# Moving the float32 side tasks of an attention block behind its values, and transposing the maxima as float32r products

## The chip, the cores and the metric

One Trainium2 chip, one core. The metric is the device time of one execution in microseconds (us), over several runs of the same kernel.

## The reference

One block of a gated cross-attention layer, then a mixture of experts, all in float32: 8 batches of 256 queries, 512 keys, width 128, 16 heads of 8, 16 experts of width 256 with the best 4 weighted.

```python
q = Q @ Wq.T + bq;  k = K @ Wk.T + bk;  v = V @ Wv.T + bv        # 16 heads of 8
scores = einsum('bqhd,bkhd->bhqk', q, k) / sqrt(8)
scores = where(mask, scores, -inf)                                # the mask is all ones
attn = softmax(scores);  out = einsum('bhqk,bkhd->bqhd', attn, v) @ Wo.T + bo
x = x + tanh(g_xattn[0]) * mha(layernorm(x), ctx, ctx)
probs = softmax(h @ router_w + router_b);  topw, topi = top_k(probs, 4);  topw /= sum(topw)
x = x + tanh(g_ffn[0]) * sum_e combine[:, e] * (gelu(h @ w1[e] + b1[e]) @ w2[e] + b2[e])   # h = layernorm(x)
```

## The kernel before

Each engine has its own instruction list, written by hand, and semaphores tie the lists together. Nothing reorders them: a line's place in the list is its place in time on that engine.

Attention is a loop over 8 batches of 8 **blocks** (`BLOCKS`), k = 0 to 63. A **quad** of heads (`HG` = 4) and one half of the queries make one row of scores. The softmax works on transposed scores, keys on partitions, so that the values product needs no transposes; for that the row maxima of the plain scores must be known first. So the scores are computed twice:

- `scores(s)` on TensorE: four products into four PSUM banks (`sc`, L1039). `row_max(s)` on VectorE reduces them (L728). There is one set of these banks, so `scores(s + 1)` waits for `row_max(s)`. They run `LEAD` = 5 ahead of the block.
- After every fourth row, `minus_max(m)` on VectorE writes the negated maxima in a high and a low part (`neg_m`, L738 and L740), task `max_t` (`transpose_max`, L1011) transposes them on TensorE into a bank, and `shift(m)` on VectorE (L747) adds them to the stacked queries, giving `q_shift`.
- `scores_t(u)` on TensorE (L1055): a **unit**, two products of keys by `q_shift` into one bank; four units in a block. ScalarE takes each with an exponential (L565).
- `values` on TensorE (L1069): exponentials by values, sixteen products in a block; ScalarE copies the result (`heads_copy`, L573).

Beside these, every block has room for one task whose result ScalarE takes (`for_act`: xn_t, k, q, attn_t, x1_t, v) and one whose result VectorE takes (`for_dve`: heads_t0 and heads_t1, L977, taken by `normalise`; max_t; wo, L989, taken by `residual` and `x1_statistics`; logits, L1004, taken by `logits_out`). `passing(b, kk)` says which: in a full batch block 0 has xn_t; 1 k and heads_t0; 2 q and heads_t1; 3 attn_t and max_t; 4 x1_t; 5 wo; 6 logits; 7 v and max_t. Units and tasks share three banks in turn, in the order of the list `ORDER`: whatever takes a bank waits until what stood three places earlier has been taken out (`next_bank`, `taken`).

In batch 0 VectorE also computes the statistics of most of x in block 1, and in batch 7 the first half of the router in block 5. After attention the experts run: products of two halves (`hidden`, `output`), gelu on ScalarE, weights on VectorE.

Of the kernel before, what the change touches and what calls it, by code (L numbers as in the profile page):

```python
# [19 lines left out]
P = 128  # L20
# [12 lines left out]
LEAD = 5  # L33
# [27 lines left out]
def build(nc, t):  # L61

    ctx = ExitStack()
    with ctx:
        def sb(name, shape, dt=F32):
            return ctx.enter_context(nc.sbuf_tensor(name, shape, dt))
# [9 lines left out]
        gates = rows[:, E + NEXP:]  # L76
        ident = sb("ident", [P, P])
        ident_b = sb("ident_b", [P, P], BF16)
        notfirst = sb("notfirst", [P, TT * NEXP])
        rw = sb("rw", [P, NEXP])  # L80
        b1 = sb("b1", [P, NEXP, MT])
# [24 lines left out]
        mask_sum = sb("mask_sum", [P, 1])  # L106
        all_kept = sb("all_kept", [1, 1], I32)
        maxes = sb("maxes", [P, 2, QT, G, HG])
        neg_m = sb("neg_m", [P, 2, QT, P])
        out_g = sb("out_g", [P, G, NQ])  # L110
        dead = sb("dead", [P, 3, QT])
        inv = sb("inv", [P, 2, H])
# [38 lines left out]
        def passing(b, kk):  # L151

            for_act = {0: ("xn_t", b + 2), 1: ("k", b + 2), 2: ("q", b + 2), 3: ("attn_t", b - 1), 4: ("x1_t", b - 2),
                       7: ("v", b + 1)}
            for_dve = {1: ("heads_t0", b - 1), 2: ("heads_t1", b - 1), 3: ("max_t", 2 * b + 1), 5: ("wo", b - 1),
                       6: ("logits", b - 2), 7: ("max_t", 2 * b + 2)}
            if b == 0:
                for_act = {1: ("k", 2), 5: ("xn_t", 2), 6: ("q", 2), 7: ("v", 1)}
            if b == B - 1:
                for_act[7] = ("x1_t", B - 2)  # L160
            found = []
            for task, at in (for_act.get(kk, ("", -1)), for_dve.get(kk, ("", -1))):
                found.append((task, at) if 0 <= at < (HALVES if task == "max_t" else B) else None)
            return found
# [2 lines left out]
        ORDER = [("max_t", 0)]  # L167
        for k in range(B * BLOCKS):
            for_act, for_dve = passing(k // BLOCKS, k % BLOCKS)
            ORDER += [("unit", HG * k), ("unit", HG * k + 1), for_dve, ("unit", HG * k + 2), ("unit", HG * k + 3), for_act]  # L170
        ORDER = [item for item in ORDER if item]
        place = {item: n for n, item in enumerate(ORDER)}

# [494 lines left out]
        def _(dve):  # L668
# [43 lines left out]
            def q_lo_half(b):  # L712
                dve.wait_ge(qhi_ok, b + 1)
                dve.scalar_tensor_tensor(out=q_lo[:, :], in0=bank_of("q", b)[:, 0:NQ], scalar=cols[:, 0:1],
                                         in1=q_hi[:, :].bitcast(F32), op0=ALU.add, op1=ALU.subtract).then_inc(qlo_ok, 1)
# [14 lines left out]
            def minus_max(m):  # L730

                dve.wait_ge(max_done, 4 * (m + 1))
                if m >= 2:
                    dve.wait_ge(mt_full, m - 1)
                top = maxes[:, m // 2 % 2, :, 2 * (m % 2):2 * (m % 2) + 2, :]
                col = neg_m[:, m % 2, :, :].rearrange("p q (i r) -> p q i r", r=R)[:, :, :, 0:4].rearrange(
                    "p q i (g s) -> p q g i s", s=2)
                dve.tensor_scalar(col[:, :, :, :, 0].bitcast(F32R), top, -1.0, None, ALU.mult).then_inc(negm_hi, 1)  # L738
                dve.wait_ge(negm_hi, m + 1)
                dve.tensor_tensor(col[:, :, :, :, 1], top, col[:, :, :, :, 0], ALU.add).then_inc(negm_ok, 1)  # L740

            def shift(m):

                dve.wait_ge(mt_full, m + 1)
                if m >= 2:
                    dve.wait_ge(st_full, 16 * (m - 1))
                dve.tensor_tensor(q_shift[:, m % 2, :, :], bank_of("max_t", m)[:, 0:NQ].unsqueeze(1).to_broadcast([P, 2, NQ]),  # L747
                                  q_stack[:, m // 2 % 2, 2 * (m % 2):2 * (m % 2) + 2, :].bitcast(F32), ALU.add).then_inc(
                    qshift_ok, 1)
# [81 lines left out]
            k_lo_half(0)  # L831
            dve.memset(minus_kept[:, :], -KEPT).then_inc(minus_ok, 1)
            dve.memset(ones[:, :], 1.0).then_inc(minus_ok, 1)
            dve.memset(neg_m[:, :, :, :], 0.0).then_inc(minus_ok, 1)
            dve.tensor_copy(bv_wide[:, :], cols[:, 3:4].to_broadcast([P, P])).then_inc(bv_ok, 1)
            dve.wait_ge(ld_ident, 16)
            dve.tensor_copy(ident_b[:, :], ident[:, :]).then_inc(ident_ok, 1)
            q_lo_half(0)
            k_lo_half(1)
            dve.wait_ge(bvo_full, 1)  # L840
# [10 lines left out]
                row_max(n)  # L851
            minus_max(0)
            shift(0)
            for k in range(B * BLOCKS):
                b, kk = k // BLOCKS, k % BLOCKS
                n = k + LEAD - 1
                if n < B * BLOCKS:
                    row_max(n)
                    if n % 4 == 3:
                        minus_max(n // 4)  # L860
                task, at = passing(b, kk)[1] or ("", 0)
                if task.startswith("heads_t"):
                    normalise(at, int(task[-1]))
                if task == "max_t":
                    shift(at)
                if task == "wo":
                    residual(at)
                    x1_statistics(at, 0)
                    if b == B - 1:
                        for step in range(1, 4):  # L870
                            x1_statistics(at, step)
                if task == "logits":
                    logits_out(at)
                if 0 < b < B - 1 and kk == 5:
                    x1_statistics(b - 1, 1)
                    x1_statistics(b - 1, 2)
                if 0 < b < B - 1 and kk == 6:
                    x1_statistics(b - 1, 3)
                if b == 0 and kk == 1:
                    dve.wait_ge(ld_x, 16)  # L880
                    x_statistics(slice(2 * QT, TT), 4 * QT + 11)
                if b == B - 1 and kk == 5:
                    router(0)
# [53 lines left out]
        def _(pe):  # L937
# [36 lines left out]
            def transpose_heads(b, q, bank):  # L974
                pe.wait_ge(heads_out, b * G + G)
                for g in range(G):
                    last = pe.transpose(bank[:, g * P:(g + 1) * P], out_g[:, g, q * P:(q + 1) * P], ident[:, :])  # L977
                last.then_inc(ht_full, 1)
# [29 lines left out]
            def transpose_max(m, bank):  # L1008
                pe.wait_ge(negm_ok, m + 1)
                for q in range(QT):  # L1010
                    last = pe.transpose(bank[:, q * P:(q + 1) * P], neg_m[:, m % 2, q, :], ident[:, :])  # L1011
                last.then_inc(mt_full, 1)

            def transpose_weights(half, out):
# [45 lines left out]
            def values(n, kt):  # L1060
# [7 lines left out]
                for i in range(HG):  # L1068
# [2 lines left out]
                last.then_inc(pv_done, 1)  # L1071

            tasks = {"xn_t": transpose_xn, "k": project_k, "q": project_q, "v": project_v, "attn_t": transpose_attn,
                     "x1_t": transpose_x1, "max_t": transpose_max, "wo": project_o, "logits": route}

            def attention(masked):
                for n in range(LEAD - 1):
                    scores(n, masked)
                transpose_max(0, next_bank("max_t", 0))
                scores(LEAD - 1, masked)  # L1080
                for k in range(B * BLOCKS):
                    for_act, for_dve = passing(k // BLOCKS, k % BLOCKS)
                    scores_t(HG * k, masked)
                    scores_t(HG * k + 1, masked)
                    if for_dve:
                        name, at = for_dve
                        if for_dve == ("logits", 0):
                            pe.wait_ge(ld_c, 64)
                        if name.startswith("heads_t"):
                            transpose_heads(at, int(name[-1]), next_bank(name, at))  # L1090
                        else:
                            tasks[name](at, next_bank(name, at))
                    if k + LEAD < B * BLOCKS:
                        scores(k + LEAD, masked)
                    scores_t(HG * k + 2, masked)
                    scores_t(HG * k + 3, masked)
                    if k % 2:
                        values(k // 2, 0)
                        values(k // 2, 1)
                    elif k:  # L1100
                        values(k // 2 - 1, 2)
                        values(k // 2 - 1, 3)
                    if for_act:
                        tasks[for_act[0]](for_act[1], next_bank(*for_act))
                pe.wait_ge(max_done, B * BLOCKS)
                transpose_weights(0, [banks[:, 2, :], banks[:, 3, :]])

# [13 lines left out]
            pe.wait_ge(sum_ok, 1)  # L1121
            pe.wait_ge(minus_ok, 2)
            pe.matmul(banks[0:1, 7, 0:1], mask_sum[:, :], ones[:, :], start=True, stop=True).then_inc(flag_full, 1)
            pe.wait_ge(ident_ok, 1)
            pe.wait_ge(klo_ok, 2)
            pe.wait_ge(qlo_ok, 2)
            pe.wait_ge(tgbo_ok, 1)
# [128 lines left out]
```

## Time and profile before

| | us |
|---|---|
| median of 3 runs | 503.26 |
| lowest, highest | 503.13, 507.21 |
| the profiled execution | 505.53 |
| its span, first to last instruction | 503.4 |
| TensorE busy | 434.7 (86%) |
| VectorE busy | 380.7 (76%) |
| ScalarE busy | 319.2 (63%) |
| GpSimd busy | 168.7 (34%) |

The profiled execution is one run; its span leaves out what lies before the first and after the last instruction. PE is TensorE, DVE is VectorE, ACT is ScalarE, POOL is GpSimd. A busy TensorE is not TensorE at its peak: each product is counted with the time that it takes to drain, though the next may have begun. A float32 product is listed as two.

### The profile page before, as it was taken

What the parts mean: (1) busy time and instruction counts of PE and PEld (TensorE: products, weight loads), DVE (VectorE), ACT (ScalarE), POOL (GpSimd) and SP (SyncE); (2) the same over time, 40 slices, a digit from 0 to 9 for tenths busy, and PEclk for the clock granted to TensorE, in tenths of its full rate; (3) what the DMA queues carried; (4) which work ended last, traced back from release to release, by engine and by line L of the source; (5) the groups of instructions that cost most, each with busy time, mean ns of one, the idle gap of its engine ahead of it and who ended that gap; (6) DMA issues with size and microseconds to landing.
All of it is one profiled execution on the core that took longest, in us unless ns stands there. A gap on an engine that the chain in (4) does not pass through costs nothing.

```text
span 503.4 us, 8046 instructions
## 1 busy us (share of the span) xinstructions
PE 434.7 (86%) x2908; PEld 300.7 (60%) x2908; DVE 380.7 (76%) x460; ACT 319.2 (63%) x481; POOL 168.7 (34%) x267
## 2 busy tenths in 40 slices
PE   4328799899998999999898685699999999999994
PEld 2104465565555555656565454478777777777783
DVE  6278776867777776788772463849999999999985
ACT  2404676667776776767677265447777777777772
POOL 6311254426465263650413234202233322222200
PEclk9655999999999999999999598789999999999999
DMA  7696334534444362331200050042323232433202
GB/s 249 192 249 149 105 83 115 165 81 136 107 114 128 85 177 65 103 99 37 69 0 3 4 169 0 18 156 83 106 104 106 104 105 104 151 137 131 85 1 86
DMA packets 34472, 52.37 MB, mean 104 GB/s; under 512 B 9104, under 2 KB 20768, under 8 KB 32704
## 3 DMA queue, kind: packets, MB, share of 16 engines
q1 hardware_dynamic: 33040, 51.04, 33.2%
q10 hardware_dynamic: 1392, 0.80, 0.6%
q8 instruction: 25, 0.41, 0.3%
q14 instruction: 15, 0.12, 0.1%
HBM read 41.20 MB, written 11.40 MB: 104 GB/s over the span
## 4 chain that ended last, share of the span: by engine, by line
DVE 45%; PE 41%; issue 7%; ACT 3%; POOL 2%; DMA 1%; DVEq 1%; ACTq 0%; POOLq 0%
DVE k_pad L895 14%; DVE maxes L728 13%; DVE probs L891 9%; PE banks L1055 9%; PE banks L1069 8%; PE banks L1039 5%; PE banks L1150 4%; PE banks L977 2%; PE banks L970 2%; PE banks L1011 1%; PE banks L1137 1%; PE banks L1139 1%; PE banks L1138 1%; PE banks L989 1%; PE banks L966 1%
## 5 line engine op out<-in xcount | busy, mean ns | idle before, releaser
L565 ACT ACTIVATE probs<-banks 128x512 f32<-128x512 f32 x256 | 137.7, 598 | 66.8 <-PE banks L1055 65.8
L728 DVE TENSOR_REDUCE maxes<-banks 128x4 f32<-128x2048 f32 x64 | 146.3, 2286 | 23.2 <-PE banks L1039 23.1
L1055 PE MATMUL banks<-q_shift,k_pad 128*128 128x256 f32 x512 | 100.4, 319 | 6.2 <-DVE logits L771 6.1
L1150 PE MATMUL banks<-k_pad,w_hi 128*128 128x512 f32 x256 | 93.7, 408 | 9.8 <-DVE k_pad L895 9.0
L891 DVE TENSOR_TENSOR probs<-probs,v_one 128x1024 f32<-128x1024 f32 x64 | 81.2, 1269 | 18.0 <-ACT probs L635 8.1
L1055 PEld LDWEIGHTS banks<-q_shift,k_pad 128*128 128x128 f32 x512 | 72.5, 195 | 36.1 <-issue 17.9
L895 DVE TENSOR_TENSOR k_pad<-probs,k_pad 128x1024 fp32r<-128x1024 f32 x63 | 89.3, 1418 | 0.8 <-ACT k_pad L641 0.7
L635 ACT ACTIVATE probs<-banks,b 128x1024 f32<-128x1024 f32 x64 | 71.6, 1118 | 28.1 <-PE banks L1139 28.1
L641 ACT ACTIVATE k_pad<-probs 128x1024 fp32r<-128x1024 f32 x64 | 67.9, 1061 | 25.6 <-PE banks L1150 21.2
L1069 PE MATMUL banks<-probs,v_one 128*32 128x256 f32 x1024 | 70.2, 393 | 0.0
L1150 PEld LDWEIGHTS banks<-k_pad,w_hi 128*128 128x128 f32 x256 | 48.8, 190 | 26.8 <-DVE k_pad L895 14.3
L458 POOL TENSOR_SCALAR w_hi<-w_raw 128x512 fp32r<-128x512 f32 x16 | 17.4, 1085 | 110.0 <-DMA w_raw<-in_experts 78.5
L1137 PE MATMUL banks<-h_lo,w_hi 128*128 128x512 f32 x128 | 52.0, 406 | 0.0
L1138 PE MATMUL banks<-h_hi,w_lo 128*128 128x512 f32 x128 | 51.8, 405 | 0.0
L1139 PE MATMUL banks<-h_hi,w_hi 128*128 128x512 f32 x128 | 51.8, 405 | 0.0
L1150 PE MATMUL banks<-k_pad,w_lo 128*128 128x512 f32 x128 | 51.1, 399 | 0.0
L1039 PE MATMUL banks<-k_pad,q_stack 32*128 32x512 f32 x256 | 34.4, 526 | 17.8 <-DVE maxes L728 15.5
L1069 PEld LDWEIGHTS banks<-probs,v_one 128*32 128x32 f32 x1024 | 27.1, 110 | 20.6 <-issue 1.3
L460 POOL TENSOR_TENSOR w_lo<-w_raw,w_hi 128x512 fp32r<-128x512 f32 x16 | 31.0, 1937 | 1.3
L1039 PEld LDWEIGHTS banks<-k_pad,q_stack 32*128 32x128 f32 x256 | 13.1, 192 | 29.2 <-DVE maxes L728 16.6
L1137 PEld LDWEIGHTS banks<-h_lo,w_hi 128*128 128x128 f32 x128 | 24.8, 194 | 6.7 <-issue 0.8
L1138 PEld LDWEIGHTS banks<-h_hi,w_lo 128*128 128x128 f32 x128 | 24.9, 195 | 6.0
(126 smaller groups left out, 412.9 us busy)
## 6 DMA issues: line engine op xcount, KB each, us to landing
v_one<-expert_weights SPq DMA_DIRECT2D x12, 1024.0 KB, 4.7
k_pad<-k_rows SPq DMA_DIRECT2D x128, 64.0 KB, 2.0
k_rows<-k_hi SPq DMA_DIRECT2D x16, 256.0 KB, 3.1
q_stack<-q_rows SPq DMA_DIRECT2D x32, 128.0 KB, 2.8
w_raw<-in_experts SPq DMA_DIRECT2D x16, 256.0 KB, 4.8
v_one<-expert_weights SPq DMA_DIRECT2D x8, 512.0 KB, 5.1
ctx_t<-in_ctx_t SPq DMA_DIRECT2D x8, 256.0 KB, 2.9
k_rows<-k_lo SPq DMA_DIRECT2D x8, 256.0 KB, 3.0
```

Of the source, the lines that this page charges most:

```text
L565: act.activation(probs[:, kt:kt + 2, i, :], bank_of("unit", u).rearrange("p (k q) -> p k q", k=2), ACT.Exp, scale=SCALE).then_inc(exp_done, 1)
L635: act.activation(gel[k % 2], hid[k % 2].rearrange("p a c -> p (a c)"), ACT.Gelu, bias=b1[:, e, k % 2:k % 2 + 1]).then_inc(gelu_ok, 1)
L641: act.activation(g_hi[:, v % 2, :], gw[v % 2], ACT.Copy).then_inc(g_hi_ok, 1)
L728: dve.tensor_reduce(maxes[:, b % 2, qt, g, :], sc, AX_X, ALU.max).then_inc(max_done, 1)
L891: dve.tensor_tensor(gw[k % 2], gel[k % 2], weights, ALU.mult).then_inc(gw_ok, 1)
L895: dve.tensor_tensor(g_lo[:, v % 2, :], gw[v % 2], g_hi[:, v % 2, :].bitcast(F32), ALU.subtract).then_inc(g_lo_ok, 1)
L1039: last = pe.matmul(sc[:, i, :], q_stack[tile, b % 2, g, qt * P:(qt + 1) * P], k_pad[s // 2 % KBUFS][tile, i, :], start=not masked, stop=True)
L1055: last = pe.matmul(bank[:, s * NQ:(s + 1) * NQ], k_pad[u // 8 % KBUFS][:, i, (kt + s) * P:(kt + s + 1) * P], q_shift[:, u // 16 % 2, g % 2 ...
L1069: last = pe.matmul(ov[R * i:R * (i + 1), :], v_one[:, b % 2, kt, HG * i + g, :], probs[:, kt, i, :], start=kt == 0, stop=kt == KT - 1)
L1137: pe.matmul(hid[k % 2][:, c, :], w_hi[:, n, w], h_lo[:, h], start=True, stop=False)
L1138: pe.matmul(hid[k % 2][:, c, :], w_lo[:, n, w], h_hi[:, h], start=False, stop=False)
L1150: last = pe.matmul(out, wt[:, n, w], gt[:, k % 2, g], start=False, stop=True, skip_group_check=True)
```

## The change

On TensorE heads_t, wo and logits move from between the block's two pairs of units to the end of the block, behind `values` and the `for_act` task. max_t keeps its place. `ORDER` says the same for the banks. On VectorE `row_max` in block k is now that of row k + 5 instead of k + 4 (the first of them goes ahead of the loop), so each VectorE step of a task stands one row of maxima later; `shift` moves ahead of the block's `row_max`. `neg_m` becomes float32r, and max_t is a float32r product with an identity of that type (one more copy on VectorE at the start) instead of a float32 transpose.

```diff
@@ ORDER
             for_act, for_dve = passing(k // BLOCKS, k % BLOCKS)
-            ORDER += [("unit", HG * k), ("unit", HG * k + 1), for_dve, ("unit", HG * k + 2), ("unit", HG * k + 3), for_act]
+            is_max = for_dve is not None and for_dve[0] == "max_t"
+            ORDER += [("unit", HG * k), ("unit", HG * k + 1), for_dve if is_max else None, ("unit", HG * k + 2),
+                      ("unit", HG * k + 3), for_act, None if is_max else for_dve]
@@ minus_max
-                dve.tensor_scalar(col[:, :, :, :, 0].bitcast(F32R), top, -1.0, None, ALU.mult).then_inc(negm_hi, 1)
+                dve.tensor_scalar(col[:, :, :, :, 0], top, -1.0, None, ALU.mult).then_inc(negm_hi, 1)
                 dve.wait_ge(negm_hi, m + 1)
-                dve.tensor_tensor(col[:, :, :, :, 1], top, col[:, :, :, :, 0], ALU.add).then_inc(negm_ok, 1)
+                dve.tensor_tensor(col[:, :, :, :, 1], top, col[:, :, :, :, 0].bitcast(F32), ALU.add).then_inc(negm_ok, 1)
@@ VectorE, start
             dve.tensor_copy(ident_b[:, :], ident[:, :]).then_inc(ident_ok, 1)
+            dve.tensor_copy(ident_r[:, :], ident[:, :]).then_inc(ident_ok, 1)
...
@@ VectorE, the loop
             minus_max(0)
             shift(0)
+            row_max(LEAD - 1)
             for k in range(B * BLOCKS):
                 b, kk = k // BLOCKS, k % BLOCKS
-                n = k + LEAD - 1
+                task, at = passing(b, kk)[1] or ("", 0)
+                if task == "max_t":
+                    shift(at)
+                n = k + LEAD
                 if n < B * BLOCKS:
                     row_max(n)
                     if n % 4 == 3:
                         minus_max(n // 4)
-                task, at = passing(b, kk)[1] or ("", 0)
                 if task.startswith("heads_t"):
                     normalise(at, int(task[-1]))
-                if task == "max_t":
-                    shift(at)
@@ transpose_max
                 pe.wait_ge(negm_ok, m + 1)
                 for q in range(QT):
-                    last = pe.transpose(bank[:, q * P:(q + 1) * P], neg_m[:, m % 2, q, :], ident[:, :])
+                    last = pe.matmul(bank[:, q * P:(q + 1) * P], neg_m[:, m % 2, q, :], ident_r[:, :], start=True, stop=True)
@@ TensorE, the loop
                     scores_t(HG * k, masked)
                     scores_t(HG * k + 1, masked)
-                    if for_dve:
-                        name, at = for_dve
-                        if for_dve == ("logits", 0):
-                            pe.wait_ge(ld_c, 64)
-                        if name.startswith("heads_t"):
-                            transpose_heads(at, int(name[-1]), next_bank(name, at))
-                        else:
-                            tasks[name](at, next_bank(name, at))
+                    if name == "max_t":
+                        transpose_max(at, next_bank(name, at))
                     if k + LEAD < B * BLOCKS:
                         scores(k + LEAD, masked)
...
                     if for_act:
                         tasks[for_act[0]](for_act[1], next_bank(*for_act))
+                    if for_dve == ("logits", 0):
+                        pe.wait_ge(ld_c, 64)
+                    if name.startswith("heads_t"):
+                        transpose_heads(at, int(name[-1]), next_bank(name, at))
+                    elif name in ("wo", "logits"):
+                        tasks[name](at, next_bank(name, at))
```

TensorE in a full batch, from the second pair of units of block 1 to the scores of block 3. k is L966, q L962, heads_t L977 (copies of the heads times the identity), max_t L1011, scores L1039, units L1055, values L1069. Before:

```order
L1055 MATMUL banks<-q_shift,k_pad 128x256 x4
L1069 MATMUL banks<-probs,v_one 32x256 x8
L966 MATMUL banks<-ctx_t,wqkvo 128x512
L1055 MATMUL banks<-q_shift,k_pad 128x256 x4
L977 MATMUL banks<-ident,out_g 128x128 x4
L1039 MATMUL banks<-k_pad,q_stack 128x512 x4
L1055 MATMUL banks<-q_shift,k_pad 128x256 x4
L1069 MATMUL banks<-probs,v_one 32x256 x8
L962 MATMUL banks<-xn_t,wqkvo 128x256
L1055 MATMUL banks<-q_shift,k_pad 128x256 x4
L1011 MATMUL banks<-ident,neg_m 128x128 x2
L1039 MATMUL banks<-k_pad,q_stack 128x512 x4
```

The same stretch now, where lines are numbered five higher, up to max_t of block 3:

```order
L1060 MATMUL banks<-q_shift,k_pad 128x256 x4
L1074 MATMUL banks<-probs,v_one 32x256 x8
L971 MATMUL banks<-ctx_t,wqkvo 128x512
L982 MATMUL banks<-ident,out_g 128x128 x4
L1060 MATMUL banks<-q_shift,k_pad 128x256 x4
L1044 MATMUL banks<-k_pad,q_stack 128x512 x4
L1060 MATMUL banks<-q_shift,k_pad 128x256 x4
L1074 MATMUL banks<-probs,v_one 32x256 x8
L967 MATMUL banks<-xn_t,wqkvo 128x256
L982 MATMUL banks<-ident,out_g 128x128 x4
L1060 MATMUL banks<-q_shift,k_pad 128x256 x4
L1016 MATMUL banks<-ident_r,neg_m 128x128 x2
```

Both heads_t have gone behind k and q, and two units now stand between heads_t1 and max_t.

VectorE beside it, from normalise of heads_t0 (the reciprocal) to the maxima behind the shift. Before:

```order
L754 RECIPROCAL inv<-banks 128x16
L756 TENSOR_TENSOR attn<-banks,inv 128x4x4x8
L728 TENSOR_REDUCE maxes<-banks 128x4
L754 RECIPROCAL inv<-banks 128x16
L756 TENSOR_TENSOR attn<-banks,inv 128x4x4x8
L728 TENSOR_REDUCE maxes<-banks 128x4
L738 TENSOR_SCALAR neg_m<-maxes 128x2x2x4
L740 TENSOR_TENSOR neg_m<-maxes,neg_m 128x2x2x4
L747 TENSOR_TENSOR q_shift<-banks,q_stack 128x512
L728 TENSOR_REDUCE maxes<-banks 128x4 x2
```

Now, where lines are numbered three higher, with the maxima ahead of it:

```order
L731 TENSOR_REDUCE maxes<-banks 128x4 x3
L757 RECIPROCAL inv<-banks 128x16
L759 TENSOR_TENSOR attn<-banks,inv 128x4x4x8
L731 TENSOR_REDUCE maxes<-banks 128x4
L741 TENSOR_SCALAR neg_m<-maxes 128x2x2x4
L743 TENSOR_TENSOR neg_m<-maxes,neg_m 128x2x2x4
L757 RECIPROCAL inv<-banks 128x16
L759 TENSOR_TENSOR attn<-banks,inv 128x4x4x8
L750 TENSOR_TENSOR q_shift<-banks,q_stack 128x512
L731 TENSOR_REDUCE maxes<-banks 128x4 x3
```

One more row of maxima stands ahead of each normalise, and the second one has come between the negated maxima and the shift.

TensorE from the first units of block 5 to max_t of block 7, with wo (L989) and logits (L1004). Before:

```order
L1055 MATMUL banks<-q_shift,k_pad 128x256 x4
L989 MATMUL banks<-wqkvo,attn_t 128x128 x2
L1039 MATMUL banks<-k_pad,q_stack 128x512 x4
L1055 MATMUL banks<-q_shift,k_pad 128x256 x4
L1069 MATMUL banks<-probs,v_one 32x256 x8
L1055 MATMUL banks<-q_shift,k_pad 128x256 x4
L1004 MATMUL banks<-rw,xn_t 128x16 x2
L1039 MATMUL banks<-k_pad,q_stack 128x512 x4
L1055 MATMUL banks<-q_shift,k_pad 128x256 x4
L1069 MATMUL banks<-probs,v_one 32x256 x8
L1055 MATMUL banks<-q_shift,k_pad 128x256 x4
L1011 MATMUL banks<-ident,neg_m 128x128 x2
```

Now:

```order
L1060 MATMUL banks<-q_shift,k_pad 128x256 x4
L1044 MATMUL banks<-k_pad,q_stack 128x512 x4
L1060 MATMUL banks<-q_shift,k_pad 128x256 x4
L1074 MATMUL banks<-probs,v_one 32x256 x8
L994 MATMUL banks<-wqkvo,attn_t 128x128 x2
L1060 MATMUL banks<-q_shift,k_pad 128x256 x4
L1044 MATMUL banks<-k_pad,q_stack 128x512 x4
L1060 MATMUL banks<-q_shift,k_pad 128x256 x4
L1074 MATMUL banks<-probs,v_one 32x256 x8
L1009 MATMUL banks<-rw,xn_t 128x16 x2
L1060 MATMUL banks<-q_shift,k_pad 128x256 x4
L1016 MATMUL banks<-ident_r,neg_m 128x128 x2
```

wo has gone from ahead of block 5's scores to behind its values, and logits likewise in block 6.

## Rows read from the trace of the kernel before

**Rows 1.** The chain of waits, stretch 66 to 260: start us, us, what
```profile
70.79 1.09 PE banks L970 x8
...
100.53 1.09 PE banks L970 x8
...
222.93 1.09 PE banks L970 x8
...
251.86 1.09 PE banks L970 x8
```

**Rows 2.** Timeline of TensorE, batch 3: start us, us, instruction, count [idle before <- releaser]
```profile
137.43 1.07 PE L1069 MATMUL banks<-probs,v_one 128*32 128x256 f32 x16
138.43 1.13 PE L966 MATMUL banks<-ctx_t,wqkvo 128*128 128x512 f32 x2
...
140.34 0.66 PE L977 MATMUL banks<-ident,out_g 128*128 128x128 f32 x4 [0.31 <-ACT k_all L549]
140.92 0.51 PE L1039 MATMUL banks<-k_pad,q_stack 32*128 32x512 f32 x4
...
142.03 1.07 PE L1069 MATMUL banks<-probs,v_one 128*32 128x256 f32 x16
...
144.40 0.41 PE L1011 MATMUL banks<-ident,neg_m 128*128 128x128 f32 x2 [0.20 <-DVE neg_m L740]
144.73 0.50 PE L1039 MATMUL banks<-k_pad,q_stack 32*128 32x512 f32 x4
...
149.89 0.44 PE L996 MATMUL banks<-ident,xn 128*128 128x128 f32 x2
...
150.30 0.72 PE L1055 MATMUL banks<-q_shift,k_pad 128*128 128x256 f32 x4
151.29 0.71 PE L989 MATMUL banks<-wqkvo,attn_t 128*128 128x128 f32 x4 [0.27 <-ACT x_t L584]
151.94 0.50 PE L1039 MATMUL banks<-k_pad,q_stack 32*128 32x512 f32 x4
...
155.78 0.51 PE L1039 MATMUL banks<-k_pad,q_stack 32*128 32x512 f32 x4 [0.66 <-DVE maxes L728]
...
159.21 0.41 PE L1011 MATMUL banks<-ident,neg_m 128*128 128x128 f32 x2 [0.58 <-DVE neg_m L740]
...
161.66 1.16 PE L970 MATMUL banks<-wqkvo,ctx_t 128*128 128x128 f32 x8
162.57 0.60 PE L1055 MATMUL banks<-q_shift,k_pad 128*128 128x256 f32 x3
```

**Rows 3.** The chain of waits, stretch 131 to 163, one pair of units
```profile
147.27 0.47 PE banks L1055 x4
```

**Rows 4.** Timeline of VectorE, same batch
```profile
141.03 0.26 DVE L754 RECIPROCAL inv<-banks 128x16 f32<-128x16 f32 x1 [1.81 <-PE banks L977]
...
141.53 2.28 DVE L728 TENSOR_REDUCE maxes<-banks 128x4 f32<-128x2048 f32 x1
...
145.45 2.28 DVE L728 TENSOR_REDUCE maxes<-banks 128x4 f32<-128x2048 f32 x1
...
153.44 2.28 DVE L728 TENSOR_REDUCE maxes<-banks 128x4 f32<-128x2048 f32 x1
```

**Rows 5.** Timeline of TensorE, end of batch 7
```profile
281.18 2.28 PE L1055 MATMUL banks<-q_shift,k_pad 128*128 128x256 f32 x8 [6.07 <-DVE logits L771]
```

**Rows 6.** Timeline of all engines, batch 0
```profile
49.72 2.28 DVE L728 TENSOR_REDUCE maxes<-banks 128x4 f32<-128x2048 f32 x1
...
52.06 0.50 PE L1039 MATMUL banks<-k_pad,q_stack 32*128 32x512 f32 x4 [2.26 <-DVE maxes L728]
...
55.49 0.41 PE L1011 MATMUL banks<-ident,neg_m 128*128 128x128 f32 x2 [0.60 <-DVE neg_m L740]
```

**Rows 7.** Stretches: busy us of PE, PEld, DVE, ACT, POOL; granted clock, DMA share, GB/s
```profile
51.00:52.00 1.00, 0.00 (x0) 0.00 (x0) 1.00 (x1) 0.03 (x1) 1.00 (x2) 1.00 0.42 160
277.00:278.00 1.00, 0.00 (x0) 0.00 (x0) 0.93 (x8) 0.00 (x0) 0.17 (x1) 0.50 0.00 0
```

More of the change, by code:

```diff
@@ L78, in build @@
         ident_b = sb("ident_b", [P, P], BF16)
+        ident_r = sb("ident_r", [P, P], F32R)
         notfirst = sb("notfirst", [P, TT * NEXP])
@@ L108, in build @@
         maxes = sb("maxes", [P, 2, QT, G, HG])
-        neg_m = sb("neg_m", [P, 2, QT, P])
+        neg_m = sb("neg_m", [P, 2, QT, P], F32R)
         out_g = sb("out_g", [P, G, NQ])
@@ L833, in _ @@
             dve.memset(ones[:, :], 1.0).then_inc(minus_ok, 1)
-            dve.memset(neg_m[:, :, :, :], 0.0).then_inc(minus_ok, 1)
+            dve.memset(neg_m[:, :, :, :].bitcast(F32), 0.0).then_inc(minus_ok, 1)
             dve.tensor_copy(bv_wide[:, :], cols[:, 3:4].to_broadcast([P, P])).then_inc(bv_ok, 1)
@@ L1073, in _ @@
             tasks = {"xn_t": transpose_xn, "k": project_k, "q": project_q, "v": project_v, "attn_t": transpose_attn,
-                     "x1_t": transpose_x1, "max_t": transpose_max, "wo": project_o, "logits": route}
+                     "x1_t": transpose_x1, "wo": project_o, "logits": route}
             def attention(masked):
@@ L1082, in attention @@
                     for_act, for_dve = passing(k // BLOCKS, k % BLOCKS)
+                    name, at = for_dve or ("", 0)
                     scores_t(HG * k, masked)
                     scores_t(HG * k + 1, masked)
-                    if for_dve:
-                        name, at = for_dve
-                        if for_dve == ("logits", 0):
-                            pe.wait_ge(ld_c, 64)
-                        if name.startswith("heads_t"):
-                            transpose_heads(at, int(name[-1]), next_bank(name, at))
-                        else:
-                            tasks[name](at, next_bank(name, at))
+                    if name == "max_t":
+                        transpose_max(at, next_bank(name, at))
                     if k + LEAD < B * BLOCKS:
@@ L1123, in _ @@
             pe.matmul(banks[0:1, 7, 0:1], mask_sum[:, :], ones[:, :], start=True, stop=True).then_inc(flag_full, 1)
-            pe.wait_ge(ident_ok, 1)
+            pe.wait_ge(ident_ok, 2)
             pe.wait_ge(klo_ok, 2)
```

## The prediction

> **What bounds the kernel now.** I read the page for the shape, then the chain of waits for the long middle part (attention, 38 to 275 us), then the timeline of one batch, engine by engine. The chain passes task v (L970), the last of each batch, once per batch: batch 1 takes 100.53 - 70.79 = 29.74 us, batches 2 to 5 together 222.93 - 100.53 = 122.40, so 30.60 each, batch 6 takes 251.86 - 222.93 = 28.93 [rows 1]. So attention is one loop of 8 blocks per batch, and what counts is what TensorE does and waits for in a block.
>
> A block's fixed work, start to start: scores and the second pair of units 1.11 (140.92 to 142.03), values 1.00 (137.43 to 138.43), the first pair of units 0.47 [rows 2, 3]. That is 2.58, times 8 is 20.6. The tasks add some 5.6: v 0.91, x1_t 0.41, wo 0.65, each of two heads_t 0.58, each of two max_t 0.33 [rows 2], with k, q, attn_t, xn_t and logits (together 1.7) like them. So 26.2 us of work in 30.6; 4.4 us per batch are waits. VectorE's loop is shorter still: scores to maxima 0.56, maxima 2.29, 0.04 back, so 2.88 a block, 23 a batch. Neither engine is full; they hold each other up in turn.
>
> The reader sees the waits as idle brackets [rows 2]. An idle bracket leaves out 0.27 of drain, which the row ahead of it counts as busy. (a) heads_t1 at 140.34 waits for ScalarE's copy of k, 1.91 after k was issued, and the scores stand behind it in line: 0.9 us. (b) max_t at 144.40 and at 159.21 waits for the negated maxima: 0.5 and 0.85. (c) wo at 151.29 waits for the second copy of x1_t, scores behind it: 0.5. (d) the scores at 155.78 wait for maxima that began only at 153.44, 2.15 after wo was issued at 151.29, since VectorE first waited for wo and ran residual and statistics [rows 2, 4]: 0.7. (e) some 0.9 in pieces: a bank held by xn_t's copy ahead of heads_t0, and scores that wait for the maxima before them.
>
> **The change, by a walk through a batch.** Only heads_t, wo and logits move: behind values and behind the ScalarE task. VectorE's matching step then falls after the maxima of the next block, so each sits under a stretch in which scores and maxima already run. Distances from scores to scores, of a full batch (blocks 0 to 7), all from steps above:
> - 0 to 1: no heads_t ahead of the scores. Maxima bound: 2.88.
> - 1 to 2: k is issued 2.11 after the scores; heads_t0 and the first unit fit in, the second unit needs k's bank: 2.11 + 1.91 + half a pair 0.24 = 4.26. Wait (a) shrinks but stays.
> - 2 to 3: maxima end at 2.84, negation 0.42, then VectorE normalises heads_t1 (0.50 from 141.03 to the next maxima at 141.53 [rows 4]), **a new wait**: max_t takes the bank three places behind heads_t1, so it waits for that normalisation, where today it waits only for the negation. 3.96, plus 0.33 to the scores: 4.29. VectorE's shift and the next maxima queue behind it.
> - 3 to 4: max_t to maxima 1.05 (144.40 to 145.45 [rows 2, 4]), 2.33, less 0.33: 3.05, as now.
> - 4 to 5: wo is gone from here: 1.11 + 1.00 + 0.41 + 0.47 = 2.99. Wait (c) is gone.
> - 5 to 6: 1.11 + 1.00 + 0.65 + 0.47, and some 0.16 of bank waits: 3.40. Wait (d) is gone.
> - 6 to 7: the residual, on wo which now ends late, holds the maxima back: wo is issued 2.28 after the scores of block 5, the maxima start 2.15 later, which is 1.03 after the scores of block 6; then 2.87 to max_t as today (141.53 to 144.40), 0.13 for the logits' copy that now stands ahead of max_t's bank, 0.33: 4.36. Today's distance is about 3.77.
> - 7 to 0: 1.11 + 1.00 + 0.91 + 0.47 = 3.48.
> The sum is 28.7 against 30.6: **1.9 a batch, 7.6 for batches 2 to 5**. In other words the waits fall from 4.4 to 2.5: (c), (d) and most of (e) leave, (a) keeps 0.5, (b) grows by 0.3. The same walk with the tasks that batches 1 and 6 lack gives 28.3 and 27.5: **1.4 each**. Batch 7 has only three blocks with scores: 0.1.
>
> **The router stall in batch 7.** TensorE stands idle 6.07 us until the logits' copy, queued behind the first router on VectorE, frees a bank; then eight unit products take 2.28 at half clock [rows 5]. With logits behind block 6's last unit, the bank is needed two units later: four of the eight products run before the stall, 1.1 saved. By the same walk the wo product no longer holds block 5's second pair, so values, heads copy and the router's exponential in line behind them come 0.6 sooner; against that the residual is 1.7 later but still ahead of the exponential. **1.7**, with 0 and 2.5 as ends.
>
> **Batch 0 pays.** VectorE computes x's statistics in block 1; the maxima behind them begin at 49.72, and the scores at 52.06 wait for those. In the new order one more row stands ahead of them. The number of maxima before the quad's end is the same, so max_t moves only from 55.49 to about 56.0. But TensorE's idle time, today 2.26 us ahead of the scores at 52.06 and a piece at 55.49, becomes one stretch of about 3.4 us [rows 6]. The clock can fall in it: at 277 it is granted at 0.50, that is 1.2 GHz, with TensorE idle since 281.18 - 6.07 = 275.1, so 1.9 us were enough there, while the 2.26 us ahead of 52.06 left it at full speed [rows 5 to 7]. If it falls, max_t, scores, units and values of one or two blocks double (a block's 2.6 becomes 5.2 against VectorE's 2.9): 1 to 3 us. I take **1.4 lost** in all, ends 0.2 and 3.5. The Trainium skill, page "TensorE: Matmul & The Clock Gate", Part 1, says that the clock is throttled by default and that activity releases it; it speaks against this part of the change, and the trace agrees: the eight products of rows 5 come just after the idle stretch and run at half clock.
>
> **The transposes.** Two transposes take 0.33 to the next start, 0.165 each. The new form, a float32r product over 128 columns, is not in this trace. The nearest rows: float32r over 256 columns, four in 0.47 to 0.67, so 0.12 to 0.17 each; and plain float32 over 128 columns, four products in 0.91 for v, 0.23 each [rows 2, 3]. So a pair changes by -0.1 to +0.13, sixteen of them by -1.6 to +2.1. I take 0, since the same type in the same loop is the nearest. The Trainium skill, page "FP8 and Floating Point Precision", says that true float32 takes four passes and reduced precision reads it as a shorter number; an estimate from that page would put the product at a quarter of v's 0.23, a pair 0.2 shorter, and the forecast 3 us lower. The trace shows that weight loads and issue keep the short ones above that, so the sum does without it. The extra cast of the identity stands in VectorE's preamble, ahead of a wait for ScalarE's first queries: free, 0.2 if not.
>
> **Sum.** 7.6 + 1.4 + 1.4 + 0.1 + 1.7 - 1.4 = 10.8. The profiled execution took 505.5 (span 503.4 and 2.1 around it), so its like would take 494.7; it was 2.3 above the median of the runs. From the median, 503.3 - 10.8 = **492.5**. The expert part, from 287 us, has no changed instruction, and merely starts earlier.
>
> **Rivals.**
> 1. *Clock and product both go badly.* The clock falls in batch 0 and stays down for two blocks (3.5), the product costs as float32 does (2.1), and the stall's exit meets a slower clock (1). 10.8 + 1.4 - 6.6 is a gain of about 5.6: 497.7, between 495.5 and 500. For: the half clock after 277. Against: batch 0 is bound by VectorE, which hides part.
> 2. *It does not do what it says.* The tasks leave the path of the scores, but the banks hand the same waits to the next unit: k's copy to the second unit (already counted), x1_t's copy to the third, wo's residual to the third of the next block. If those cost as today, (c) and (d) remain, 1.2 of the 1.9: gain 0.7 x 6, with the stall 1.7, less 1.4: 4.5, and down to 0: 499 to 503.
> 3. *Slower.* The max transposes. Both new waits in front of them sit on the only path that nothing covers: maxima, negation, normalise or logits, transpose, shift, maxima. I count +0.5 and +0.6 in a batch; over 7 batches 7.5. It decides if the four shortened blocks (0, 1, 4, 5 to 6, together 3.0 in the walk) give back less than 1.07: then batches lengthen, and with none given back and batch 0 the time is 503.3 + 7.5 + 1.4 = 512; half way 507. Against it: the blocks that shorten are those where today's bracket names the very wait that is moved.
> 4. *More than I count.* The product is short and the clock does not fall: 487 to 489.
>
> **How the numbers follow.** Forecast 0.55 (489 to 496), rival 1 0.18, rival 2 0.12, rival 3 0.08, rival 4 0.07. The range takes in the forecast, rival 1 and the upper part of rival 4: 488.5 to 500. One per cent, 5 us, is about what a measurement of this kernel tells from no change. Faster by more than that, below 498.2: 0.55 + 0.07 + 0.13 of rival 1 = 0.75; within it 0.16 (rest of rival 1, most of rival 2); slower 0.09.
>
> **What would show it.** Values tasks of the chain 28.7 apart in batches 2 to 5; no idle bracket at wo and at the scores of block 6; max_t's brackets released by the normalised heads (block 3) and by the logits' copy (block 7); the second unit of block 2 waiting for k's copy; the stall before the router's end with four unit products behind it in place of eight; in batch 0 one idle stretch above 3 us, and the granted clock there. I am wrong if the batches stay at 30 or more, or if the product's pair takes clearly more than 0.33.

## The result

| us | before | after |
|---|---|---|
| median | 504.2 (20 runs) | 501.96 (20 runs) |
| lowest, highest | 502.15, 509.36 | 499.18, 506.21 |
| profiled execution, span | 505.53, 503.4 | 499.78, 497.7 |

The ratio is 0.9946, 95% interval 0.9925 to 0.9968: a gain of 2.7 us (the two medians are 2.2 apart), clear of noise, where 10.8 were forecast, and outside the range. The two profiled executions are 5.7 us apart, so the profiles overstate the gain by about 3; where, the ledger below says.

The chain of waits after, which answers to [rows 1], at task v, now L975 (start us, us, what):

```profile
72.75 1.09 PE banks L975 x8
...
102.20 1.09 PE banks L975 x8
...
221.33 1.09 PE banks L975 x8
...
249.25 1.09 PE banks L975 x8
```

Batch 1 takes 29.45 where it took 29.74; batches 2 to 5 take 119.13 / 4 = **29.78** each where they took 30.60; batch 6 takes 27.92 where it took 28.93. The forecast had 28.3, 28.7 and 27.5.

The timeline of TensorE in batch 3 after, which answers to [rows 2] (units L1060, scores L1044, heads_t L982, max_t L1016, wo L994):

```profile
140.95 0.51 PE L1044 MATMUL banks<-k_pad,q_stack 32*128 32x512 f32 x4
...
143.59 0.60 PE L982 MATMUL banks<-ident,out_g 128*128 128x128 f32 x4
...
145.09 0.51 PE L1060 MATMUL banks<-q_shift,k_pad 128*128 128x256 f32 x2 [0.66 <-ACT q_all L547]
145.43 0.34 PE L1016 MATMUL banks<-ident_r,neg_m 128*128 128x128 f32 x2
145.70 0.51 PE L1044 MATMUL banks<-k_pad,q_stack 32*128 32x512 f32 x4
...
151.92 0.50 PE L1044 MATMUL banks<-k_pad,q_stack 32*128 32x512 f32 x4
...
154.19 0.71 PE L994 MATMUL banks<-wqkvo,attn_t 128*128 128x128 f32 x4
154.65 0.72 PE L1060 MATMUL banks<-q_shift,k_pad 128*128 128x256 f32 x4
155.30 0.51 PE L1044 MATMUL banks<-k_pad,q_stack 32*128 32x512 f32 x4
...
159.21 0.44 PE L1016 MATMUL banks<-ident_r,neg_m 128*128 128x128 f32 x2 [0.62 <-DVE logits L774]
```

The brackets at heads_t1, at wo and at block 6's scores are gone, as forecast. The scores of block 5 come at 151.92, of block 6 155.30, 3.38 apart (forecast 3.40). But in block 3 a bracket of 0.66 has appeared that the forecast did not have: the second unit, at 145.09, waits for the copy of q. From the scores of block 2 to those of block 3 it takes 145.70 - 140.95 = 4.75, forecast 4.29, before 3.81. The bracket at max_t of block 7 is 0.62, released by the logits' copy, as forecast. ScalarE in the same place says why q's copy is late:

```profile
144.29 0.38 ACT L576 ACTIVATE out_g<-banks 128x256 f32<-128x256 f32 x1 [1.27 <-PE banks L982]
144.57 0.47 ACT L547 ACTIVATE q_all<-banks,cols 128x256 f32<-128x256 f32 x1
```

The copy of q (L547) stands behind the copy of the batch's first heads (L576), and that waits for the transposes L982: it would overwrite the heads that heads_t1 of the batch before still has to read. heads_t1 used to be issued in mid block, at 140.34, ahead of the scores of block 2; now it stands behind q, at 143.59.

**Ledger of the two profiled executions**, all in us gained (minus is lost), from first scores on. The first scores come at these times, before and after:

```profile
23.92 0.80 PE L1039 MATMUL banks<-k_pad,q_stack 32*128 32x512 f32 x4 [1.91 <-DVE all_kept L848]
```

```profile
23.18 0.80 PE L1044 MATMUL banks<-k_pad,q_stack 32*128 32x512 f32 x4 [1.92 <-DVE all_kept L852]
```

Start-up 0.74; batch 0 (first scores to v: 46.87, then 49.57) -2.70; batch 1 0.29; batches 2 to 5 3.27; batch 6 1.01; batch 7 from its v to the values behind the stall (251.86 to 283.45, then 249.25 to 279.35) 1.49; the rest, mostly the experts, 1.60. The start-up and the rest hold no changed step but the cast of the identity. First scores stand near 23.2 or near 23.95 in the profiles of the runs below without regard to the change, and the rest ranges from 217.2 to 220.4. What the change did is the middle: 0.29 + 3.27 + 1.01 + 1.49 - 2.70 = 3.4, near the 2.7 of the ratio.

### The profile page after: what moved, and what is told of

It reads as the page before. It is cut to its first block, busy times and chain, and to the rows that moved or that the text cites. A ratio compares the mean times of both kernels' runs of the same rounds, so it can differ in the third digit from the quotient of the medians.

```text
span 497.7 us, 8047 instructions
## 1 busy us (share of the span) xinstructions
PE 432.5 (87%) x2908; PEld 301.3 (61%) x2908; DVE 383.3 (77%) x461; ACT 319.3 (64%) x481; POOL 169.1 (34%) x267
## 4 chain that ended last, share of the span: by engine, by line
PE 68%; DVE 21%; issue 4%; ACT 3%; POOL 2%; DMA 1%; ACTq 0%; DVEq 0%; POOLq 0%
PE banks L1156 15%; PE banks L1060 12%; PE banks L1074 11%; DVE maxes L731 8%; PE banks L1044 6%; PE banks L1144 5%; PE banks L1143 5%; PE banks L1145 5%; DVE k_pad L900 3%; DVE probs L896 2%; PE banks L975 2%; PE banks L1016 1%; PE banks L967 1%; PE banks L971 1%; PE banks L994 1%
## 5 line engine op out<-in xcount | busy, mean ns | idle before, releaser
L1060 PE MATMUL banks<-q_shift,k_pad 128*128 128x256 f32 x512 | 102.0, 319 | 9.3 <-DVE logits L774 5.1
L1060 PEld LDWEIGHTS banks<-q_shift,k_pad 128*128 128x128 f32 x512 | 73.1, 196 | 33.4 <-issue 10.9
L1156 PEld LDWEIGHTS banks<-k_pad,w_hi 128*128 128x128 f32 x256 | 48.5, 189 | 25.9 <-DVE k_pad L900 14.0
L1044 PE MATMUL banks<-k_pad,q_stack 32*128 32x512 f32 x256 | 34.8, 531 | 11.3 <-DVE maxes L731 8.9
L1074 PEld LDWEIGHTS banks<-probs,v_one 128*32 128x32 f32 x1024 | 27.2, 111 | 20.9 <-issue 1.7
L1145 PEld LDWEIGHTS banks<-h_hi,w_hi 128*128 128x128 f32 x128 | 24.8, 194 | 5.6
```

What stands on the lines that cost most here:

```text
L1060: last = pe.matmul(bank[:, s * NQ:(s + 1) * NQ], k_pad[u // 8 % KBUFS][:, i, (kt + s) * P:(kt + s + 1) * P], q_shift[:, u // 16 % 2, g % 2 ...
L1074: last = pe.matmul(ov[R * i:R * (i + 1), :], v_one[:, b % 2, kt, HG * i + g, :], probs[:, kt, i, :], start=kt == 0, stop=kt == KT - 1)
L1145: last = pe.matmul(hid[k % 2][:, c, :], w_hi[:, n, w], h_hi[:, h], start=False, stop=True)
L1156: last = pe.matmul(out, wt[:, n, w], gt[:, k % 2, g], start=False, stop=True, skip_group_check=True)
```

## The experiments

Ratios are to the kernel before, run beside it on the same chip. Each run has one profile, so what is said of its clock and of batch 0 rests on one execution.

**1. The product alone.** The kernel before with this product, and with what it needs (`neg_m` and the identity in float32r, and the cast of the identity); the order is as before:

```diff
-                    last = pe.transpose(bank[:, q * P:(q + 1) * P], neg_m[:, m % 2, q, :], ident[:, :])
+                    last = pe.matmul(bank[:, q * P:(q + 1) * P], neg_m[:, m % 2, q, :], ident_r[:, :], start=True, stop=True)
```

> The kernel before with one part of the change: maxima transposed as float32r products, neg_m float32r, the extra cast of the identity; order as before. Theory (the new form costs what the old one did; everything came from the order): full batches 30.6 us, from max_t to the scores behind it 0.33 to 0.37, time as before within 1 us. Rival (the product itself gives the gain, since it is one short pass): max_t to scores 0.2 or less, full batches 30.2 or less, 2 to 3 us faster.

Ratio 1.0002 (0.9976 to 1.0028). The chain at task v:

```profile
100.52 1.09 PE banks L972 x8
...
222.94 1.09 PE banks L972 x8
```

122.42 / 4 = 30.6, as before. In this loop the float32r product costs what the transpose did: from max_t to the scores it takes 0.34, before 0.34.

**2. The order alone.** The changed kernel with the float32 transpose and its types turned back.

> The changed kernel with float32 transposes of the maxima as before; only the order is changed. Theory: full batches 29.8 us as in the changed kernel, time as the changed kernel within 1 us, 2 to 3 below before. Rival (product gives the gain): batches above 30.2, time as before.

Ratio 0.9941 (0.9917 to 0.9964), the changed kernel's. The chain:

```profile
102.20 1.09 PE banks L973 x8
...
221.54 1.09 PE banks L973 x8
```

119.34 / 4 = 29.8. With run 1 this puts all of the gain on the order.

**3. Batch 0: the statistics one block earlier.**

```diff
-                if b == 0 and kk == 1:
+                if b == 0 and kk == 0:
                     dve.wait_ge(ld_x, 16)
                     x_statistics(slice(2 * QT, TT), 4 * QT + 11)
```

> The changed kernel with x's statistics of batch 0 one block earlier on VectorE, so that they stand behind the same row of maxima as in the kernel before. Theory (batch 0 lost 2 us by the one long idle stretch of TensorE, the half clock behind it, and a negation of the maxima that is blocked for 1.1 us by a GpSimd subtraction): no idle stretch above 2.6 us on TensorE in batch 0, no half clock from 56 to 60, negation back at 0.19, task v of batch 0 about 2 us earlier relative to the first units, total 1.5 to 3 us below the changed kernel; full batches unchanged at 29.8. Rival (batch 0 lost it to the new order itself): task v no earlier, time as the changed kernel.

Ratio 0.9895 (0.9868 to 0.9923), median 499.36: by the ratios and by the medians 2.6 below the changed kernel. The timeline in batch 0 of this run, scores and negation:

```profile
52.07 0.80 PE L1044 MATMUL banks<-k_pad,q_stack 32*128 32x512 f32 x4 [2.13 <-DVE maxes L731]
...
55.47 0.19 DVE L743 TENSOR_TENSOR neg_m<-maxes,neg_m 128x16 fp32r<-128x16 f32 x1
```

and of the changed kernel, with max_t behind it:

```profile
52.52 1.58 POOL L427 TENSOR_SCALAR xn<-x_sb,meanvar,rstd 128x128 f32<-128x128 f32 x2 [10.32 <-issue]
...
54.75 1.26 POOL L471 TENSOR_TENSOR k_lo<-k_all,k_hi 128x512 fp32r<-128x512 f32 x1
54.80 1.25 DVE L743 TENSOR_TENSOR neg_m<-maxes,neg_m 128x16 fp32r<-128x16 f32 x1
...
56.20 0.41 PE L1016 MATMUL banks<-ident_r,neg_m 128*128 128x128 f32 x2 [3.25 <-DVE neg_m L743]
```

followed by a stretch (busy us of PE, PEld, DVE, ACT, POOL; granted clock, DMA share, GB/s), of the changed kernel first, then of run 3:

```profile
57.00:58.00 1.00, 1.00 (x7) 0.73 (x4) 0.96 (x2) 0.00 (x0) 0.00 (x0) 0.50 0.00 0
```

```profile
53.00:54.00 1.00, 1.00 (x8) 0.78 (x11) 1.00 (x1) 0.36 (x1) 0.49 (x1) 0.50 0.00 0
```

Two things are to be seen. First, TensorE's idle stretch is 3.25 in the changed kernel (plus drain) and 2.13 with the statistics early; behind the long one the clock stands at 0.50, 1.2 GHz. Second, the low half of the negated maxima, L743, 0.19 us elsewhere, takes 1.25 beside GpSimd's subtraction L471: it starts 0.05 behind it and ends 0.04 behind it. GpSimd's list has the normalisation of x (L427), which waits for the statistics, ahead of its work on k. With the statistics late both are late (L427 at 52.52, in run 3 at 49.99), and the work on k meets the negation; with them early the negation takes 0.19 again. One expectation missed: the clock still fell in this run for one stretch, from about 52 to 55, though the idle time was 2.13, so batch 0 took 47.46, 2.1 less than 49.57 but 0.6 more than before. This run changes the idle stretch, the clock behind it and the blocked negation together, so it shows their sum and not the share of each.

**4. Two buffers for the copied heads.**

```diff
-        out_g = sb("out_g", [P, G, NQ])
+        out_g = sb("out_g", [P, 2, G, NQ])
...
-                    wait(act, ht_full, 2 * (n // G))
-                act.activation(out_g[:, n % G, :], ov, ACT.Copy).then_inc(heads_out, 1)
+                    wait(act, ht_full, 2 * (n // G - 1))
+                act.activation(out_g[:, n // G % 2, n % G, :], ov, ACT.Copy).then_inc(heads_out, 1)
...
-                    last = pe.transpose(bank[:, g * P:(g + 1) * P], out_g[:, g, q * P:(q + 1) * P], ident[:, :])
+                    last = pe.transpose(bank[:, g * P:(g + 1) * P], out_g[:, b % 2, g, q * P:(q + 1) * P], ident[:, :])
```

> The changed kernel with two buffers for the copied heads (out_g), by batch parity, so that the copy of a batch's first heads need not wait for heads_t1 of the batch before. Theory (in block 2 heads_t1 now stands behind q, ScalarE's heads copy waits for it, q's copy stands behind that copy, and the second unit of block 3 waits 0.66 us for q's bank): that wait goes or falls below 0.2, distance of scores from block 2 to 3 from 4.75 to 4.3, full batches from 29.8 to about 29.35, total 2 to 3 us below the changed kernel. Rival (q's copy is late because of the exponentials ahead of it, or max_t waits for the normalised heads anyway): batches stay within 0.1 of 29.8.

Ratio 0.9866 (0.9838 to 0.9894), median 498.05. Chain, then timeline of all engines in batch 3, with the scores of blocks 2 and 3:

```profile
103.53 1.09 PE banks L975 x8
...
220.80 1.09 PE banks L975 x8
```

```profile
141.83 0.51 PE L1044 MATMUL banks<-k_pad,q_stack 32*128 32x512 f32 x4
...
144.08 0.38 ACT L576 ACTIVATE out_g<-banks 128x256 f32<-128x256 f32 x1 [0.18 <-PE banks L1074]
...
144.48 0.60 PE L982 MATMUL banks<-ident,out_g 128*128 128x128 f32 x4
144.68 0.47 ACT L547 ACTIVATE q_all<-banks,cols 128x256 f32<-128x256 f32 x1 [0.22 <-PE banks L967]
...
144.83 0.87 PE L1060 MATMUL banks<-q_shift,k_pad 128*128 128x256 f32 x4
...
145.75 0.30 PEld L1016 LDWEIGHTS banks<-ident_r,neg_m 128*128 128x128 f32 x2 [0.25 <-DVE attn L759]
145.75 0.44 PE L1016 MATMUL banks<-ident_r,neg_m 128*128 128x128 f32 x2
...
146.12 0.50 PE L1044 MATMUL banks<-k_pad,q_stack 32*128 32x512 f32 x4
```

117.27 / 4 = 29.32, so 0.47 a batch less. The heads' copy now begins at 144.08, ahead of heads_t1's 144.48; q's copy follows at 144.68, and the units at 144.83 are four again with no bracket inside. This shows the missed wait and its price. And max_t (its weight load, PEld) now waits for the normalised heads (L759): from the scores of block 2 to those of block 3 it takes 146.12 - 141.83 = 4.29, the forecast's number with the forecast's wait. In this run the half clock in batch 0 lasted twice as long as in the changed kernel, and batch 0 took 50.61. The second buffer is not the reason: run 7, without it, took 50.54; in both the first scores come near 23.95, and in the four profiles with late statistics whose first scores come near 23.2 (changed kernel, runs 2, 6 and 8) batch 0 took 49.5 to 49.6. By the ratios the run is 4.0 us below the changed kernel, where batches 1 to 6 give 2.3; the difference is within the two intervals.

**5. Both mends.**

> The changed kernel with both mends: x's statistics one block earlier in batch 0, and two buffers for the copied heads. Theory (the two costs are apart from each other): full batches 29.32 us as with two buffers alone; negation of the maxima in batch 0 at 0.19; total about 497, 2 below statistics alone and 1 or more below two buffers alone. Rival (half clock in batch 0 depends on where its spans fall, not on the statistics): batch 0 ends no earlier than with two buffers alone, total 498.

Ratio **0.9804** (0.9777 to 0.9832), median 494.79, against 505.57 of the kernel before: 2.0% below it, the fastest here. (The 505.57 is the median of the kernel before that ran beside runs 5 to 8.) Chain, then timeline in batch 0:

```profile
70.05 1.09 PE banks L975 x8
...
99.07 1.09 PE banks L975 x8
...
216.34 1.09 PE banks L975 x8
...
244.27 1.09 PE banks L975 x8
```

```profile
51.33 0.50 PE L1044 MATMUL banks<-k_pad,q_stack 32*128 32x512 f32 x4 [1.24 <-DVE maxes L731]
...
54.42 0.19 DVE L743 TENSOR_TENSOR neg_m<-maxes,neg_m 128x16 fp32r<-128x16 f32 x1
...
54.75 0.41 PE L1016 MATMUL banks<-ident_r,neg_m 128*128 128x128 f32 x2 [0.59 <-DVE neg_m L743]
```

Batch 0 takes 46.86, as before the change; the idle stretch is 1.24, and the granted clock stayed at full speed behind it (1.00 from 51 to 53). The stretch is shorter than in run 3 for a reason that neither mend gives: everything started 0.76 earlier (first scores at 23.19 and 23.95), yet full clock came back later, at 49.6 and not at 48.5, so TensorE's slow work ahead of the stretch reached nearer to the end of it. That is argued from the two profiles, and how often the clock stays up in this kernel they do not say. Batches 2 to 5 take 29.32 each.

**6, 7 and 8. Parts of the order.** From the changed kernel; `LATE` names the tasks that go to the end of the block. The others stay between the pairs of units, with their VectorE steps ahead of the next maxima:

```diff
+LATE = ("heads_t0", "heads_t1")          # run 6;  run 7: ("wo", "logits");  run 8: ("heads_t0", "wo", "logits")
...
+                    if name not in LATE:
+                        dve_task()
                     if k + LEAD < B * BLOCKS:
                         scores(k + LEAD, masked)
...
+                    if name in LATE:
+                        dve_task()
```

> Only the two heads_t go behind the values; wo and logits stay between the pairs of units, their VectorE steps ahead of the next maxima as before. Theory (moving the heads gives little: the first unit pair and q's copy take over the wait): full batches 30.2 to 30.7 us, time as before within 1.5 us. Rival (heads_t carry most of the gain): 29.9 or less.

> Only wo and logits go behind the values; both heads_t stay between the pairs of units. Theory (here lies the gain: scores of block 5 no longer wait behind wo, nor those of block 6 for late maxima, and the router stall is left with four unit products): full batches about 29.8 to 30.0 us, the stall's four products moved as in the changed kernel, time 2 to 3 us below before. Rival (the gain is split evenly): 30.2.

> The changed kernel but heads_t1 stays between the pairs of units of block 2 (heads_t0, wo, logits are late). Then neither ScalarE's heads copy nor max_t of block 3 waits for heads_t1 or its normalisation. Theory: scores of block 1 to block 3 in about 8.8 us (changed kernel 9.19), full batches about 29.4 us, total 1.5 to 2.5 below the changed kernel. Rival (heads_t1 ahead of the scores costs its 0.58 on the path and the wait for k's copy returns in front of it): batches 29.8 or more.

The chains at task v, run 6, run 7, run 8:

```profile
102.58 1.09 PE banks L984 x8
...
225.51 1.09 PE banks L984 x8
```

```profile
103.85 1.09 PE banks L984 x8
...
222.49 1.09 PE banks L984 x8
```

```profile
101.69 1.09 PE banks L984 x8
...
131.02 1.09 PE banks L984 x8
...
161.16 1.90 PE banks L984 x8
```

Run 6, only heads_t moved: 122.93 / 4 = 30.73 a batch, 0.13 longer than before; ratio 1.0068 (1.0041 to 1.0095), 3.4 us longer, where its expectation had the time as before within 1.5. Most of that is batch 0, where the statistics are late in this run too: it took 49.56. Run 7, only wo and logits: 118.64 / 4 = 29.66, ratio 0.9934 (0.9912 to 0.9956). So the whole gain in the batches is wo's and logits' (0.94 a batch), and moving the heads costs 0.12 to 0.13 a batch in either company (30.60 to 30.73, 29.66 to 29.78). The even split is refuted. Run 8, heads_t1 back in mid block: batch 2 takes 29.33, as with two buffers, without needing them. Its batches 3 and 4 took 30.14 and 30.17. In batch 3 the granted clock fell to 0.50 at about 159.4 and came back at 162.8, with TensorE busy but for the bracket of 0.62 at max_t that every batch has:

```profile
160.00:161.00 1.00, 1.00 (x12) 0.21 (x4) 1.00 (x1) 0.24 (x1) 0.69 (x4) 0.50 0.39 107
```

Task v of batch 3 is issued within that stretch, so both batches share the loss: 1.65 us over two of 29.33. Outside of batch 0 and of what follows the router stall no other profile has such a stretch in attention, and why it fell there stays open. Ratio 0.9931 (0.9907 to 0.9954), 0.8 us below the changed kernel, where 1.5 to 2.5 were expected.

## Why the prediction was wrong

The direction was right and so were most of the places; the size was four times too large. The steps that failed are two terms of the walk, the first pair of units and block 2 to 3, and the price of batch 0. Distances from scores to scores in a full batch (batch 3):

| blocks | before | forecast | after | run 4 |
|---|---|---|---|---|
| 0 to 1 | 3.71 | 2.88 | 3.05 | 3.05 |
| 1 to 2 | 4.59 | 4.26 | 4.44 | 4.44 |
| 2 to 3 | 3.81 | 4.29 | 4.75 | 4.29 |
| 3 to 4 | 3.05 | 3.05 | 3.05 | 3.05 |
| 4 to 5 | 4.16 | 2.99 | 3.17 | 3.17 |
| 5 to 6 | 3.84 | 3.40 | 3.38 | 3.38 |
| 6 to 7 | 3.77 | 4.36 | 4.28 | 4.28 |
| 7 to 0 | 3.67 | 3.48 | 3.67 | 3.66 |
| sum | 30.60 | 28.7 | 29.79 | 29.32 |

The columns before and after agree with runs 6 and 7: blocks 0 to 3, where the heads moved, lose 0.13, and blocks 4 to 7, where wo and logits moved, give 0.94. Step by step:

- **"The first pair of units 0.47": wrong.** I took it from a piece of the chain [rows 3] as a distance from start to start. It is what the chain gave the pair once the piece before it had been charged to its modelled end. The distance was there to be read in the timeline before, units then scores of block 0 of batch 3, and units then logits:

```profile
131.97 0.72 PE L1055 MATMUL banks<-q_shift,k_pad 128*128 128x256 f32 x4
132.62 0.50 PE L1039 MATMUL banks<-k_pad,q_stack 32*128 32x512 f32 x4
...
154.03 0.74 PE L1055 MATMUL banks<-q_shift,k_pad 128*128 128x256 f32 x4
154.61 0.51 PE L1004 MATMUL banks<-rw,xn_t 128*128 128x16 f32 x4
```

0.65 with scores behind, 0.58 with a task behind, not 0.47. Before the change two blocks of a batch have scores behind the pair and six a task, so a batch's work is near 27.2 (an estimate: 26.2 + 2 x 0.18 + 6 x 0.11), and its waits near 3.4, not 4.4. In the walk the pair stands whole ahead of the scores in 0 to 1, 4 to 5 and 7 to 0, and by half in 1 to 2, where the half took 0.43 and not 0.24. These measured 3.05, 3.17, 3.67 and 4.44 where I had 2.88, 2.99, 3.48 and 4.26: **0.72 of the 1.1 missing in a batch.** The walk could have been checked against 7 to 0: nothing changes there, it took 3.67 before, and I had 3.48, a gain without a cause.
- **"2 to 3: 4.29": wrong by 0.46.** I named the wait of max_t for the normalised heads and missed a longer one: the heads' copy waits for heads_t1, q's copy stands behind it, and the second unit waits for that. In the changed kernel the wait that I named does not show, since max_t is held longer by the unit ahead of it. Run 4 removes the missed wait, and then the named one is there, at 4.29. (The terms as I wrote them, 2.84 + 0.42 + 0.50, give 3.76 and not the 3.96 that I used; the way from one engine to the next makes up the difference.) These two misses, less 0.1 where I was high, are the 1.1: 28.7 forecast, 29.8 measured.
- **3 to 4 (3.05) and 6 to 7 (4.28 for 4.36): right**, with the logits' copy ahead of max_t; and so was the end of waits (c) and (d). **5 to 6 (3.38 for 3.40) is luck in its number**: wo took 0.46 (154.19 to 154.65) where I had 0.65, and the pair behind it 0.65 (154.65 to 155.30) where I had 0.47.
- **Batch 1: 1.4 forecast, 0.3 measured; batch 6: 1.4 and 1.0.** In batch 1 it is the same two misses: 29.45 measured, 28.3 forecast, and run 4 takes 28.99. Batch 6 has no q, and so only the first: run 4 leaves it at 27.92.
- **Router stall: right in kind, a little high.** The stretch of batch 7 in the ledger gained 1.49, where 1.7 and 0.1 were forecast. Four unit products are left behind the stall, which saves 1.0 of the 1.1; before there were eight [rows 5]:

```profile
278.12 1.23 PE L1060 MATMUL banks<-q_shift,k_pad 128*128 128x256 f32 x4 [5.07 <-DVE logits L774]
```

- **Batch 0: right in kind, twice the price.** 2.7 for 1.4, inside the ends named. The stretch became 3.25 with drain beside it, and the clock fell behind it. I had not seen that the later statistics also push GpSimd's subtraction into the negation; max_t comes 1.45 later after the first scores (31.57, then 33.02), 1.06 of it the blocked negation. The other 1.25 are lost behind it, where the half clock is; no run changed the clock alone.
- **The transposes: right.** Zero, by run 1. The estimate from four passes and one, 3 us lower, is refuted by the ratio of run 1, 1.0002 (0.9976 to 1.0028).
- **The sum**: 12.2 without batch 0 became 6.1, and 1.4 became 2.7.

Rival 3 is the nearest to what run 6 shows: the path through maxima, negation, transposes and shift did lengthen, 4.75 + 4.28 against 3.81 + 3.77, by 1.4 a batch, more than the 1.07 I counted, and what the other blocks gave back was 2.3. It was overcome, not absent. Rival 2 in part as well: a bank's wait does move to the next unit (q's copy), though not x1_t's or wo's.

## What to carry to other kernels

Take the fixed work of a loop from starts in the timeline, never from durations in the chain, and between the same two neighbours as in the new order: an error of 0.18 in a step that four of eight blocks repeat was about two thirds of the miss in a batch. Where the change leaves a block alone, the forecast must give that block's old distance; here it did not. When a product is moved later, list what it releases as well as what it waits for: here the buffer that it reads had a writer on a third engine, with other copies in line behind. And if a move delays the work of one stretch, see which instructions of other engines it now meets; the mends for both (a second buffer, the statistics one block earlier) took the gain from 0.5% to 2.0%.

## What the runs showed of the hardware

A VectorE subtraction of 16 elements a partition, both inputs in SBUF, took 1.25 us in place of 0.19 when it started 0.05 us after a GpSimd subtraction over SBUF. The Trainium skill, page "SBUF — State Buffer", section "SBUF: two separate sides", says that such a VectorE instruction and a GpSimd one that reads SBUF exclude each other, the later one waiting for the whole of the first; the trace agrees, 54.80 to 56.05 beside 54.75 to 56.01, in run 4 again 1.24 us from 55.53 beside 55.47 to 56.73, and in the runs where the two did not meet it stayed at 0.19 (before, 3 and 5).

The granted clock fell to 1.2 GHz with idle stretches of TensorE of 3.25 us (after) and 2.13 us (run 3), and did not with 2.26 us (before) or 1.24 us (run 5); in run 8 it fell once with TensorE busy. The length alone does not decide. What it costs: 1.65 us for the stretch from 159.4 to 162.8 in run 8, where TensorE had no other wait; in batch 0, where TensorE waits for VectorE in part, runs 3 and 5 differ by 0.6 (47.46 and 46.86), and a stretch twice as long goes with 1.0 more (49.57 and 50.61). Runs of one kernel scatter by up to 7 us here; the clock in batch 0 and the 0.75 us in the first scores are a part of it, and where the rest comes from stays open.
